# Group statistics between convolution layers: 14 of 16 units aggregated behind half 27, the last two halves read from PSUM beside their eviction, another order of steps for the variance

### What is the reference?

```python
x: (8, 16, 512, 512) float32
def _gn(v, G=8, eps=1e-5):            # mean and variance over a group of 2 channels and all pixels
    g = v.reshape(B_, G, C_ // G, H_, W_)
    m = jnp.mean(g, axis=(2, 3, 4), keepdims=True)
    s = jnp.var(g, axis=(2, 3, 4), keepdims=True)
    return ((g - m) / jnp.sqrt(s + eps)).reshape(v.shape)
# layer 0: 3x3, reflected borders, kernel mixed of 3 experts by a softmax of the pooled channels
x = x + _L0_conv_ref(_gn(x), L0_conv_w_experts, L0_conv_bias, L0_conv_fc_w, L0_conv_fc_b)
# layers 1 and 2: 3x3, circular borders (written as a product of Fourier transforms)
x = x + _L1_conv_ref(_gn(x), L1_conv_weight)
x = x + _L2_conv_ref(_gn(x), L2_conv_weight)
# layer 3: 5 taps on the diagonal, zero borders
x = x + _L3_conv_ref(_gn(x), L3_conv_filter_w)
return x
```

### What was edited?

The statistics of units 0 to 13 are aggregated once half 27's are known (before those of half 28), scaled by 14/16, with eps added; unit 14 is aggregated before half 30 and added with weight 1/16. For halves 30 and 31 VectorE reads PSUM: first the second bank of the half, then, when ScalarE has evicted the first bank, the first bank; ScalarE evicts the second bank when VectorE has read it. These statistics lack the layer's offset, which is added to unit 15's mean. The variance is computed with the mean copied out of PSUM once, a product of mean and negated PSUM mean, and a last step that adds and bounds; the separate copy of the mean and TensorE's wait for it go.

```diff
--- before.py
+++ after.py
@@ -48,8 +48,9 @@
 SCRATCH = 4096
 GROUP_EPS = 1e-5
 DMA = 16
-SMALL_STEPS = 36
-WHOLE, FIRST_PART, LAST_PART = 0, 1, 2
+SMALL_STEPS = 54
+WHOLE, LAST_PART = 0, 1
+DIRECT = HALVES - 2
 
 
 def build(nc, x, experts, w12, w3, eye_square, eye_diagonal, averages, small, inside, out, edges):
...
@@ -162,6 +163,9 @@
 
         def evict_level(img, layer, n):
             return img * (LAST * HALVES) + (layer * HALVES + n + 1)
+
+        def direct_level(img, layer, n):
+            return img * (LAST * 2) + (layer * 2 + n - DIRECT + 1)
 
         def out_level(img, n):
             return img * HALVES + (n + 2)
@@ -511,6 +515,15 @@
                 act.wait_ge(conv_done, level)
                 u, m = divmod(n, 2)
                 at = PAD - LEAN if layer == LAST - 1 else PAD
+                if n >= DIRECT:
+                    nc.scalar.activation(image[:, u, 2 * m, at:at + W], psum[:, n % 4, 0, :], ACT.Identity,
+                                         bias=square_offset[:, :], scale=1.0).then_inc(first_evicted, 1)
+                    level = act.to_reg(direct_level(img, layer, n))
+                    act.wait_ge(filled, 1)
+                    act.wait_ge(second_seen, level)
+                    nc.scalar.activation(image[:, u, 2 * m + 1, at:at + W], psum[:, n % 4, 1, :], ACT.Identity,
+                                         bias=square_offset[:, :], scale=1.0).then_inc(evicted, 1)
+                    return
                 nc.scalar.activation(image[:, u, 2 * m:2 * m + 2, at:at + W], psum[:, n % 4, :, :], ACT.Identity,
                                      bias=square_offset[:, :], scale=1.0).then_inc(evicted, 1)
@@ -626,27 +639,65 @@
                 nc.vector.bn_stats(stats[:, u, 2 * m, :], image[:, u, 2 * m, at:at + W])
                 nc.vector.bn_stats(stats[:, u, 2 * m + 1, :], image[:, u, 2 * m + 1, at:at + W]).then_inc(stats_done, 1)
 
+            def direct_statistics(img, layer, n):
+
+                level = dve.to_reg(conv_level(img, layer, n))
+                dve.wait_ge(filled, 1)
+                dve.wait_ge(conv_done, level)
+                u, m = divmod(n, 2)
+                nc.vector.bn_stats(stats[:, u, 2 * m + 1, :], psum[:, n % 4, 1, :]).then_inc(second_seen, 1)
+                level = dve.to_reg(direct_level(img, layer, n))
+                dve.wait_ge(filled, 1)
+                dve.wait_ge(first_evicted, level)
+                nc.vector.bn_stats(stats[:, u, 2 * m, :], psum[:, n % 4, 0, :]).then_inc(stats_done, 1)
+
             def spread(img, t, first, n):
 
                 small(img, nc.vector.bn_aggr(t[:, :], stats[:, first:first + n, :, :].rearrange("p u k s -> p (u k s)")))
-                return nc.vector.scalar_tensor_tensor(t[:, 1:2], t[:, 0:1], t[:, 0:1], t[:, 1:2], ALU.mult, ALU.add)
+                small(img, nc.vector.scalar_tensor_tensor(t[:, 1:2], t[:, 0:1], t[:, 0:1], t[:, 1:2], ALU.mult, ALU.add))
+
+            def known_statistics(img, layer, n):
+
+                level = dve.to_reg(stats_level(img, layer, n - 1))
+                dve.wait_ge(filled, 1)
+                dve.wait_ge(stats_done, level)
+
+            def most_units(img, layer):
+
+                known_statistics(img, layer, DIRECT - 2)
+                spread(img, early_agg, 0, UNITS - 2)
+                small(img, nc.vector.tensor_scalar(early_agg[:, :], early_agg[:, :], (UNITS - 2) / UNITS, None, ALU.mult))
+                small(img, nc.vector.tensor_scalar(early_agg[:, 1:2], early_agg[:, 1:2], GROUP_EPS, None, ALU.add))
+
+            def next_to_last_unit(img, layer):
+
+                known_statistics(img, layer, DIRECT)
+                spread(img, middle_agg, UNITS - 2, 1)
+                nc.vector.scalar_tensor_tensor(early_agg[:, :], middle_agg[:, :], 1 / UNITS, early_agg[:, :],
+                                               ALU.mult, ALU.add).then_inc(early_done, 1)
+
+            def last_unit(img, layer):
+
+                known_statistics(img, layer, HALVES)
+                small(img, nc.vector.bn_aggr(agg[:, :], stats[:, UNITS - 1, :, :].rearrange("p k s -> p (k s)")))
+                small(img, nc.vector.tensor_scalar(agg[:, 0:1], agg[:, 0:1], square_offset[:, :], None, ALU.add))
+                nc.vector.scalar_tensor_tensor(agg[:, 1:2], agg[:, 0:1], agg[:, 0:1], agg[:, 1:2], ALU.mult, ALU.add).then_inc(agg_done, 1)
 
             def layer_statistics(img, layer):
 
                 for n in range(HALVES):
-                    if n == HALVES - 1:
-                        level = dve.to_reg(stats_level(img, layer, 2 * UNITS - 3))
-                        dve.wait_ge(filled, 1)
-                        dve.wait_ge(stats_done, level)
-                        spread(img, early_agg, 0, UNITS - 1).then_inc(early_done, 1)
-                    half_statistics(img, layer, n)
+                    if n == DIRECT - 2:
+                        most_units(img, layer)
+                    if n == DIRECT:
+                        next_to_last_unit(img, layer)
+                    if n >= DIRECT:
+                        direct_statistics(img, layer, n)
+                    else:
+                        half_statistics(img, layer, n)
                     if layer == 2 and n - 6 in [2 * u for u in EARLY_AT]:
                         with dve.If(img < N_IMG - 1):
                             next_statistics(img, EARLY[EARLY_AT.index((n - 6) // 2)])
-                level = dve.to_reg(stats_level(img, layer, HALVES - 1))
-                dve.wait_ge(filled, 1)
-                dve.wait_ge(stats_done, level)
-                spread(img, agg, UNITS - 1, 1).then_inc(agg_done, 1)
+                last_unit(img, layer)
 
             def stats_level(img, layer, n):
                 return img * (LAST * HALVES) + (layer * HALVES + n + 1)
@@ -674,11 +725,9 @@
                 level = dve.to_reg(n)
                 dve.wait_ge(filled, 1)
                 dve.wait_ge(mean_done, level)
-                nc.vector.tensor_copy(mom[:, :], moments_ps)
-                small(img, nc.vector.tensor_scalar(minus_mean[:, :], moments_ps[:, 0:1], -1.0, None, ALU.mult))
-                small(img, nc.vector.scalar_tensor_tensor(var[:, :], mom[:, 0:1], minus_mean[:, :], mom[:, 1:2],
-                                                          ALU.mult, ALU.add))
-                nc.vector.tensor_scalar(var_eps[:, :], var[:, :], 0.0, GROUP_EPS, ALU.max, ALU.add).then_inc(var_eps_done, 1)
+                small(img, nc.vector.tensor_copy(mean[:, :], moments_ps[:, 0:1]))
+                small(img, nc.vector.scalar_tensor_tensor(minus_square[:, :], mean[:, :], -1.0, moments_ps[:, 0:1], ALU.mult, ALU.mult))
+                nc.vector.tensor_scalar(var_eps[:, :], moments_ps[:, 1:2], minus_square[:, :], GROUP_EPS, ALU.add, ALU.max).then_inc(var_eps_done, 1)
 
             def inverse_deviation(img, n):
@@ -764,14 +813,12 @@
                         weights(square_w[:, 0:SQUARE_COLS], w12_in[:, 0:SQUARE_COLS], eye_sq[:, 0:SQUARE_COLS]).then_inc(weights_done, 1)
                     else:
                         weights(square_w[:, 0:LEAN_COLS], w12_in[:, SQUARE_COLS:], eye_sq[:, 2 * SQUARE_COLS:]).then_inc(weights_done, 1)
-                    nc.vector.tensor_copy(mean[:, :], mom[:, 0:1]).then_inc(mean_ready, 1)
                     move_square(img, layer, n)
                     layer_statistics(img, layer)
                 n = layer_level(img, LAST)
                 layer_moments(img, n)
-                nc.vector.tensor_copy(mean[:, :], mom[:, 0:1])
                 nc.vector.tensor_scalar(beyond[:, :, :, :].rearrange("p k s c -> p (k s c)"), inside_sb[:, 1, :, :, :].rearrange("p k s c -> p (k s c)"),
-                                        mom[:, 0:1], None, ALU.mult).then_inc(level_done, 1)
+                                        moments_ps[:, 0:1], None, ALU.mult).then_inc(level_done, 1)
                 inverse_deviation(img, n)
                 weights(diagonal_w[:, :], w3_in[:, :], eye_dg[:, :]).then_inc(weights_done, 1)
                 move_diagonal(img, n)
@@ -953,7 +1000,7 @@
                 level = pe.to_reg(square_layers(img, layer - 1))
                 pe.wait_ge(filled, 1)
                 pe.wait_ge(early_done, level)
-                nc.tensor.matmul(moments_ps, group_avg[:, FIRST_PART, :], early_agg[:, :], start=True, stop=False, skip_group_check=True)
+                nc.tensor.matmul(moments_ps, group_avg[:, WHOLE, :], early_agg[:, :], start=True, stop=False, skip_group_check=True)
                 level = pe.to_reg(layer_level(img, layer))
                 pe.wait_ge(filled, 1)
                 pe.wait_ge(agg_done, level)
@@ -1007,9 +1054,6 @@
                             pe.wait_ge(square_offset_done, level)
                         square_half(img, layer, u, 0)
                         if layer > 0 and u == 0:
-                            level = pe.to_reg(img * (LAST - 1) + layer)
-                            pe.wait_ge(filled, 1)
```

(13 more changed lines are left out.)

### What did one profiled run look like?

How to read it: one execution, slowest core, us unless ns; L and a number is a source line. 1 busy time by engine, 2 the same in 40 slices (tenths; PEclk the granted TensorE clock), 3 DMA queues, 4 the chain that set the end, 5 groups by cost and what they waited for, 6 DMA issues and landing times.

```text
span 3268.6 us, 123552 instructions
## 1 busy us (share of the span) xinstructions
PE 2811.5 (86%) x51470; PEld 1305.7 (40%) x51470; DVE 1459.2 (45%) x2600; ACT 1149.6 (35%) x1099; POOL 687.2 (21%) x2122
## 2 busy tenths in 40 slices
PE   0999869998699987999869998799987999779997
PEld 0354423555235432345324453233632445324453
DVE  5544345444445434444344453444534445344431
ACT  0433333423334233333333333333333333433334
POOL 2222212212122121221212212122121221212211
PEclk9999989999899998999989999899998999989998
DMA  7767487764877648777587675866767766687645
GB/s 262 210 185 193 157 316 206 194 188 162 315 191 204 198 172 310 184 193 214 201 280 181 179 227 214 266 181 173 215 244 248 183 177 198 274 242 182 164 123 208
DMA packets 115312, 687.63 MB, mean 210 GB/s; under 512 B 30976, under 2 KB 31616, under 8 KB 34048
## 3 DMA queue, kind: packets, MB, share of 16 engines
q0 software_dynamic: 56320, 339.54, 34.8%
q1 hardware_dynamic: 58368, 339.46, 34.0%
HBM read 137.01 MB, written 134.49 MB: 83 GB/s over the span
## 4 chain that ended last, share of the span: by engine, by line
PE 80%; DMA 7%; issue 6%; DVE 4%; ACT 1%; POOL 1%; DVEq 0%; SPq 0%; another core or an unknown queue 0%; ACTq 0%; POOLq 0%
PE psum L832 67%; PE psum L861 11%; DMA out<-image 4%; DMA image<-x 2%; DVE early_agg L631 1%; ACT image L514 1%; DVE stats L627 1%; DVE stats L626 1%; ACT image L530 1%; PE psum L878 0%; PE psum L960 0%; PE psum L935 0%; POOL root L368 0%; DMA image<-image 0%; DVE square_w L697 0%
## 5 line engine op out<-in xcount | busy, mean ns | idle before, releaser
L832 PE MATMUL psum<-image,square_w 64*32 64x512 f32 x40960 | 2259.9, 599 | 96.0 <-issue 64.3
L832 PEld LDWEIGHTS psum<-image,square_w 64*32 64x32 f32 x40960 | 1073.3, 107 | 1245.7 <-issue 1213.0
L514 ACT ACTIVATE image<-psum,square_offset 128x1024 f32<-128x1024 f32 x768 | 857.4, 1116 | 1613.4 <-PE psum L832 1410.7
L626 DVE BATCH_NORM_STATS2 stats<-image 128x6 f32<-128x512 f32 x768 | 533.1, 694 | 1169.7 <-ACT image L514 1168.7
L861 PE MATMUL psum<-image,diagonal_w 64*32 64x512 f32 x8192 | 499.4, 631 | 101.4 <-issue 72.1
L627 DVE BATCH_NORM_STATS2 stats<-image 128x6 f32<-128x512 f32 x768 | 519.5, 676 | 0.0
L407 POOL DMA_DIRECT2D image<-image x360 | 178.5, 496 | 1576.6 <-PE psum L832 847.1
L609 DVE BATCH_NORM_STATS2 raw_stats<-image 128x6 f32<-128x512 f32 x512 | 315.4, 680 | 335.6 <-DMA image<-x 321.2
L530 ACT ACTIVATE image<-psum,offset 128x1024 f32<-128x1024 f32 x232 | 251.1, 1112 | 381.6 <-DMA out<-image 182.3
L861 PEld LDWEIGHTS psum<-image,diagonal_w 64*32 64x32 f32 x8192 | 174.4, 111 | 400.7 <-issue 399.8
L409 POOL DMA_DIRECT2D image<-image x360 | 177.3, 492 | 20.3 <-issue 18.1
(11 more groups left out here) (81 smaller groups left out, 454.7 us busy)
## 6 DMA issues: line engine op xcount, KB each, us to landing
image<-image SPq DMA_DIRECT2D x752, 259.0 KB, 5.2
image<-image POOLq DMA_DIRECT2D x744, 259.0 KB, 5.2
image<-x POOLq DMA_DIRECT2D x128, 1036.0 KB, 11.1
out<-image SPq DMA_DIRECT2D x128, 1024.0 KB, 12.0
image<-image SPq DMA_DIRECT2D x16, 194.2 KB, 5.5
image<-image POOLq DMA_DIRECT2D x16, 194.2 KB, 4.3
image<-image POOLq DMA_DIRECT2D x32, 64.8 KB, 4.5
image<-image SPq DMA_DIRECT2D x16, 64.8 KB, 6.3
```

The source lines that it names most:

```text
L514: nc.scalar.activation(image[:, u, 2 * m:2 * m + 2, at:at + W], psum[:, n % 4, :, :], ACT.Identity, bias=square_offset[:, :], scale=1.0).t ...
L626: nc.vector.bn_stats(stats[:, u, 2 * m, :], image[:, u, 2 * m, at:at + W])
L832: last = nc.tensor.matmul(psum[Q * cg:Q * cg + Q, n % 4, h, :], *p[t], start=(t == 0), stop=(t == taps(layer) - 1), tile_position=(SIDE * ...
```

### How fast was the old version?

| | before |
|---|---|
| time, median of 3 | 3271.92 us (3270.18 to 3273.8) |
| the profiled execution, its own time | 3270.29 us |
| its span | 3268.6 us |
| mean granted clock of TensorE | 0.942 |
| TensorE matmul (PE) busy | 2811.5 us, 86% |
| VectorE (DVE) busy | 1459.2 us, 45% |
| ScalarE (ACT) busy | 1149.6 us, 35% |
| GpSimd (POOL) busy | 687.2 us, 21% |
| chain that ended last | PE 80%, DMA 7%, issue 6%, DVE 4%, ACT 1%, POOL 1% |

### Faster or slower?

New time over old: 0.9958, so close to no change.

The changed kernel takes 3257.26 us (median of 10 runs, 3250.88 to 3263.66) against 3271.05 us of the kernel before, measured beside it (10 runs, 3264.43 to 3275.19). The ratio is 0.9958, 95% interval 0.9947 to 0.9969: faster by 14 us, where 39 us were forecast (3272 to 3233 us).

What follows compares the result with a forecast made beforehand. VectorE's aggregation queue, and after layer 2 the eviction, was taken to bound the boundaries where TensorE stands still. Savings of 36 us plus 3 us for missed clock falls gave 3272 - 39 = 3233 us, range 3220 to 3246.

Steps and rivals of the forecast that it cites:

- start them 1.88 us (1.22 us) earlier: Between layers: the last half's statistics begin 1.88 us earlier, after layer 2 1.22 us, by moved aggregation and split eviction.
- the moved work fits into VectorE's idle time before half 30: Near a layer's end: the aggregation moved four halves forward fits into VectorE's idle time; no cost was counted.
- The saving per gap: Each boundary between layers: net 1.73 us shorter, after layer 2 1.07 us; 36 us over 16 and 8 boundaries.
- The dependent steps ahead of the second small matmul: Behind the last statistics: one added step, the offset onto the mean, costs about 0.25 us with its wait.
- the shorter variance: Behind the last statistics in each boundary: one step less in the variance gives back about 0.1 us.
- the price of a gap: All 24 boundaries: gap savings count in full towards the end time, 16 x 1.73 + 8 x 1.07 = 36 us.
- falls of the clock that a shorter gap would miss: Gaps between layers: a shorter gap may miss the fall to half clock in a few boundaries, 3 us in all.
- the way to the other side: After TensorE's restart: clock back later, over 3.6 us more half-speed work per boundary, costing 43 us, ending at 3279; slower 0.02.

### Why was the prediction wrong?

- The direction and the place were right. The forecast said that VectorE's aggregation of 15 units, and after layer 2 the eviction, delayed the last statistics, and that the change would start them 1.88 us (1.22 us) earlier. In the trace after, they start 0.01 us behind the eviction's start. The remark that the moved work fits into VectorE's idle time before half 30 doesn't hold after layers 0 and 1: it delays that half's statistics by 1.1 us, and they clear the last half by 0.17 us. That this cost nothing was luck.
- The saving per gap was over-sized, by three small terms. The last pair of statistics takes 1.58 us up to the aggregation in place of 1.39 us, because the second waits 0.78 us behind the start of the first, for an eviction of 0.69 us; this had not been counted. The dependent steps ahead of the second small matmul cost 0.32 us more, 0.25 were taken, and the shorter variance gave 0.06 us, 0.1 were taken. So the first gap, after layer 0, got shorter by 7.63 - 6.20 = 1.43 us (forecast 1.73), and the one after layer 2 by 7.01 - 6.25 = 0.76 us (forecast 1.07): 28.6 us in all 24, where the sum had 36.
- The step that failed is the price of a gap: each microsecond taken off was counted as one off the end, with 3 us more for falls of the clock that a shorter gap would miss. Not one of the 24 falls was missed in the trace after. The clock falls to 0.50 (1.2 GHz) some 4 us after TensorE's last large matmul, before as after, and stays low over the restart; the time at half clock around the boundaries stayed (180.9 and 184.3 us), but less of it lies in the idle gap (83.7 to 46.6 us) and more over work (97.2 to 137.7 us). That costs 40.5 / 2 = 20 us, of which 4 us came back with less half-speed time away from the boundaries (197.6 to 188.7 us): the layers were 16.2 us longer.
- This is the main cause of 14 us in place of 39: 7.4 us were lost by the small terms, 3 us by falls that did not go away, 16.2 us by layers longer at half clock, and 2.2 us were gained ahead of the first boundary and behind the last; that leaves 14.6 us in the traces. With unread matmuls that fill TensorE's waits in the gaps, the clock stayed at 1.00, and the same change was worth 26.6 us (3204.24 to 3177.62 us) for 27.3 us of gap; with 22 us of idle time put back into the changed kernel, only 7.5 us came back (2 to 13 by the intervals). The eight layers 1 took 664.2 and 664.3 us with the clock held, without and with the split evictions and PSUM reads, so these cost those layers nothing.
- The forecast named the way to the other side, a clock that comes back later after the restart, needed over 3.6 us more half-speed work in each boundary for it, and said that nothing in the rows showed it. It came at 40.5 / 24 = 1.7 us. The trace of the kernel before did hold the reason, in a stretch that the forecast did not use: from 164.9 to 167.9, still in the gap, the clock was already at 0.50. As the fall comes where it came, an earlier restart lands in that stretch.
- By parts: with the aggregation moved and the variance shortened, but all halves evicted whole and their statistics taken from SBUF, the ratio was 0.9964, against 0.9958 for the whole change. So nearly all of the measured gain comes without the PSUM reads. In the traces these shortened the gaps by another 15.4 us and gave 14.0 us of it back as half-speed work; with the clock held they were worth 11.3 us (10.5 by the ratios, within some 10 us).
- That work at half clock costs half its time is borne out by its removal: with the clock held in the gaps, the kernel before took 31.0 us less over its layers 1 and 2, and half of their 63.1 us of half-speed work is 31.6 us. The Trainium skill, page "TensorE: Matmul & The Clock Gate", section "HAM oscillation — how this bites in real kernels", reckons the loss in the same way, as throttled time x (1 - 1.2/2.4), and the traces agree with it.
- What stays open: a price of half a gap is not what every run paid. The first 13 us off the gaps (the aggregation moved alone) paid nearly in full by the medians (11.8 us) and the next 15 us hardly. The half-speed time around the boundaries goes with it: 180.9, 184.3, 163.8 and 167.3 us for before, the whole change, idle time put back, and aggregation alone, because 5, 6, none and 1 of the 24 half-speed stretches last 10.2 us in place of 6.8. The other executions point the same way: their mean granted clock, over the whole span, was 0.940 to 0.945 over 22 executions of the kernel before, 0.939 to 0.946 over 10 of the whole change, 0.944 to 0.947 over 12 with idle time put back, and 0.945 to 0.950 over 11 of the aggregation alone. Why some stretches are longer, and why more in one kernel than in another, wasn't found.

### What carries over to other kernels?

Before a saved wait of TensorE is counted, look at the granted clock at the restart: if it is at 0.50 by then, an earlier restart works in the same low stretch, and about half of the saving may be lost: here 14 us came of 28.6, though one part of the change alone paid 12 us of its 13. Where a gap can't be avoided, small matmuls that nobody reads, placed in the waits on data that is ready, were worth far more here (3267 to 3204 us at an unchanged gap, and 3178 us with the change) than the work on the chain alone (3271 to 3257 us). Price each part of a change with the clock held and without: a part that shortens the chain can be worth next to nothing until the clock is held.

### What did the runs show of the hardware that was not expected?

- The fall of the clock came about 4 us after TensorE's last large matmul in spite of the two small matmuls of 0.35 us in the gap (2.0 to 5.4 us over the boundaries of both traces); with 12 extra matmuls spread over the waits of each gap (10 in the changed kernel) it stayed at 1.00 at all 24.
- The times of the changed kernel lay between 3250.88 and 3263.66 us (10 runs), with TensorE kept busy between 3177.57 and 3179.09 us (4 runs). Four runs are few, and those of the kernel before with TensorE kept busy reach from 3204.12 to 3210.46 us, so a smaller spread isn't shown.
- Keeping TensorE busy at the 24 boundaries also took 40 us of half-speed time (197.6 to 157.3 us) away elsewhere, in layer 3 and around the next image's start, in the kernel before. Why there wasn't pursued.
